# A decoder's stages: first chunk and weight splits moved ahead of the barriers, BitMlp evictions moved to VectorE

## The diff under test

- Routing stage: it also turns the four tiles of the first batch, splits the key and query weights and makes the first projection chunk of the first attention. Its products' results are copied out of PSUM before the normalisation, and the rest of the routing arithmetic (`dve_route`) is run by VectorE behind the barrier, at the start of the attention. The attention's constants and its third and fourth weights are loaded from the routing stage; these two are split ahead of projections 2 and 5 of the first batch. The zero filling of `sorted_x` is issued behind the first batch's copies, in pieces of half a row.
- Second self-attention: its first two weights are split by ScalarE and VectorE in the last four steps of BitMlp, and the third and fourth are loaded there.
- Cross attention: its first three weights, in halves, and the first audio are split by ScalarE and VectorE within the units (0 to 15) of the last batch of the second self-attention, which is taken out of the loop. GpSimd splits no weights any more.
- BitMlp: the evictions of the next batch's turned input go from ScalarE to VectorE; the bias loads wait for the first gathered tokens; GpSimd's bias add waits for VectorE's chain of factors.

```diff
@@ class Start
+        sp.wait_ge(*self.at(self.const, 16 * 4))
+        self.following.sp_constants(sp)
+        self.following.weights.sp_rest(sp)
...
+        for i in range(T):
+            pe.wait_ge(*self.at(self.norm.xn_ready, i + 1))
+            self.following.pe_turn_x(pe, i, None)
+        pe.wait_ge(*self.at(self.copied, 1))
+        self.following.pe_first_chunk(pe)
+
+    def act(self, act):
+        m = self.m
+        act.wait_ge(*self.at(self.const, 16 * 4))
+        act.activation(m.ident16[:], m.ident[:], ACT.Copy).then_inc(self.ident_made, 1)
+        self.following.weights.act(act, 0)
+        for i in range(T):
+            self.following.act_turn_x(act, i, None)
+        self.following.weights.act(act, 1)
...
         ch.put(v.tensor_copy(flat(self.total), m.ps[:, 1, 0:n]))
+        v.tensor_copy(flat(self.rank), m.ps[:, 0, 0:n]).then_inc(self.copied, 1)
+        v.wait_ge(*self.at(self.x_loaded[0], 16))
+        self.norm.dve(v, 0, lambda i: m.x[:, i, :], lambda i: m.xn[:, i, :])
+        for i in range(T):
+            self.following.dve_turn_x(v, i, None)
+        self.following.weights.dve(v, 0)
+        self.following.weights.dve(v, 1)
+
+    def dve_route(self, v):
@@ class Weights
-        if n < self.by_pool:
-            act.wait_ge(*self.at(self.high_done, n + 1))
-            act.activation(self.buf(n), self.buf(n), ACT.Copy, scale=WSCALE).then_inc(self.scaled, 1)
...
-    def pool(self, g, n):
-        g.wait_ge(*self.at(self.scaled, n + 1))
-        g.tensor_tensor(flat(self.m.w[:, n, 1]), flat(self.buf(n)), flat(self.m.w[:, n, 0]), ALU.subtract).then_inc(self.pool_low_done, 1)
@@ class Attention
+    LATER = (2, 5)
     SPLIT = (9, 11, 13)
+    PLAIN_SPLIT = (0, 2, 9)
+    AUDIO = 4
...
+            if self.rope:
+                m.fill(sp)
+            with sp.Fori(1, NB - 1) as b:
                 self.sp_batch(sp, b)
+            if not self.rope:
+                self.weights.wait(sp, len(self.weights.mats) - 1)
+                self.sp_following(sp)
+            self.sp_batch(sp, NB - 1)
...
+    def pe_first_chunk(self, pe):
+        self.of_batch(0)
+        pe.wait_ge(*self.at(self.slot_free[0], self.slot_count(0, 0)))
+        self.pe_proj(pe, 0, 0)
...
+            if self.rope and first_of(b) and n in self.LATER:
+                self.weights.act(act, self.LATER.index(n) + 2)
...
+    def act_next(self, act, u):
+        following = self.following
+        for n, at in enumerate(self.splits()):
+            if 0 <= u - at < 2:
+                following.weights.act(act, n, u - at)
+        if not self.rope and 0 <= u - self.AUDIO < C:
+            following.weights.wait(act, 0)
+            following.act_audio(act, 0, u - self.AUDIO)
+
+    def dve_next(self, v, u):
+        following = self.following
+        for n, at in enumerate(self.splits()):
+            if 0 <= u - 1 - at < 2:
+                following.weights.dve(v, n, u - 1 - at)
+        if not self.rope and u == self.AUDIO + C:
+            following.dve_audio(v, 0)
...
@@ class BitMlp
+        for t in range(T):
+            sp.wait_ge(m.gathered_first[t], 16)
         sp.dma_start(self.b1, row(io["L0_ffn_b1"], INNER)).then_inc(self.const, 16)
...
         self.sp_following(sp)
+        self.following.weights.sp_rest(sp)
...
-            if i == T - 1 and not last:
-                self.act_turn_input(act, b + 1)
...
+        if isinstance(b, int) and b == NB and i < self.following.weights.ahead:
+            self.following.weights.act(act, i)
...
+            for k in range(T):
+                v.wait_ge(*self.at(self.bank_full[k], (b + 1) * (T + 1)))
+                v.tensor_scalar(m.xt[:, 0, :, k * P:(k + 1) * P], tile3(m.ps[:, k, 0:256].bitcast(F16)), -HALF, None, ALU.add).then_inc(self.bank_free[k], 1)
...
+        if isinstance(b, int) and b == NB and 0 < i <= self.following.weights.ahead:
+            self.following.weights.dve(v, i - 1)
...
+            if has(1):
+                g.wait_ge(*self.at(self.factor_chain, (b * T + i) * self.FACTOR))
```

More of the change, by code:

```diff
@@ L29 @@
 ARENA = 27 * 1024 + 600
+ROUTING = 23 * 1024 + 512
 SIGN_PARTS = 8
@@ L260, in act @@
     def act(self, act): pass
[L261 to L264, removed]
     def dve(self, v): pass
@@ L280, in __init__ @@
         s, take = self.sem, m.take
+        m.used = ROUTING
         self.x_loaded, self.const = self.sems("x_loaded", 2, 16), s("const_loaded", 16 * 4)
@@ L291, in __init__ @@
         self.placef, self.expertf = take(NB * T), take(NSLOT)
-        self.zero = m.arena[:, ARENA - D:]
+        self.zero = m.arena[:, ARENA - D // 2:]
         self.own_made, self.counted, self.chain = s("experts_known", 1), s("tokens_counted", 1), s("chain", 60)
+        self.copied, self.ident_made = s("counts_copied", 1), s("ident16_made", 1)
         m.zero_filled, m.x_all = self.at(self.filled, 16), self.at(self.x_loaded[1], 16)
-        m.start_late = self.sp_late
+        m.start_late, m.fill, m.route = self.sp_late, self.sp_fill, self.dve_route
     def sp(self, sp):
@@ L309, in sp_late, with sp_fill @@
         self.load_x(sp, slice(1, NB), self.x_loaded[1])
-        sp.dma_start(self.io["sorted_x"].rearrange("(s p) d -> p s d", p=P),
-                     self.zero.rearrange("p (a d) -> p a d", a=1).broadcast_to([P, NSLOT, D])).then_inc(self.filled, 16)
+    def sp_fill(self, sp):
+        sp.dma_start(self.io["sorted_x"].rearrange("(p s) (h d) -> p (s h) d", p=P, h=2),
+                     self.zero.rearrange("p (a d) -> p a d", a=1).broadcast_to([P, 2 * NSLOT, D // 2])).then_inc(self.filled, 16)
     def pool(self, g):
@@ L331, in dve @@
         v.wait_ge(*self.at(self.const, 16 * 4))
-        v.tensor_copy(m.ident16[:], m.ident[:])
-        ch = Chain(self, self.chain, 60, 0)
+        ch = self.ch = Chain(self, self.chain, 60, 0)
         k = VOCAB_PER_EXPERT
@@ L349, in dve @@
         ch.put(v.tensor_copy(flat(self.total), m.ps[:, 1, 0:n]))
+        v.tensor_copy(flat(self.rank), m.ps[:, 0, 0:n]).then_inc(self.copied, 1)
[6 more added lines that the diff above has]
+    def dve_route(self, v):
+        m, ch, n = self.m, self.ch, NE * NB * T
         for t in range(1, NB * T):
@@ L367, in dve @@
                                           in1=self.base[:, e - 1:e], op0=ALU.mult, op1=ALU.add))
-        ch.put(v.tensor_tensor(flat(self.rank), m.ps[:, 0, 0:n], flat(self.before), ALU.add))
+        v.wait_ge(*self.at(self.copied, 1))
+        ch.put(v.tensor_tensor(flat(self.rank), flat(self.rank), flat(self.before), ALU.add))
         ch.wait(v)
@@ L386, with __init__ @@
 class Weights:
-    def __init__(self, phase, mats, bufs, early, ahead=0, by_pool=0):
-        self.ahead, self.by_pool = ahead, by_pool
+    def __init__(self, phase, mats, bufs, early, ahead=0):
+        self.ahead = ahead
         self.m, self.at, self.mats, self.bufs, self.early = phase.m, phase.at, mats, bufs, early
@@ L398, in __init__ @@
         self.loaded = [phase.sem(f"weight_loaded{k}", 16) for k in range(n)]
-        self.high_done, self.low_done = phase.sem("weight_high", n), phase.sem("weight_low", n - by_pool)
-        self.scaled, self.pool_low_done = phase.sem("weight_scaled", by_pool), phase.sem("weight_low_pool", by_pool)
+        self.high_done, self.low_done = phase.sem("weight_high", 2 * n), phase.sem("weight_low", 2 * n)
     def buf(self, n):
@@ L418, in sp_rest, with act, dve @@
             self.load(sp, n)
-    def act(self, act, n):
+    def act(self, act, n, half=None):
+        c = slice(0, C) if half is None else slice(C // 2 * half, C // 2 * (half + 1))
         act.wait_ge(*self.at(self.loaded[n], 16))
-        act.activation(self.m.w[:, n, 0], self.buf(n), ACT.Copy, scale=WSCALE).then_inc(self.high_done, 1)
-        if n < self.by_pool:
-            act.wait_ge(*self.at(self.high_done, n + 1))
-            act.activation(self.buf(n), self.buf(n), ACT.Copy, scale=WSCALE).then_inc(self.scaled, 1)
[L427 to L430, removed]
-    def pool(self, g, n):
-        g.wait_ge(*self.at(self.scaled, n + 1))
-        g.tensor_tensor(flat(self.m.w[:, n, 1]), flat(self.buf(n)), flat(self.m.w[:, n, 0]), ALU.subtract).then_inc(self.pool_low_done, 1)
+        act.activation(self.m.w[:, n, 0, c], self.buf(n)[:, c], ACT.Copy, scale=WSCALE).then_inc(self.high_done, 2 if half is None else 1)
+    def dve(self, v, n, half=None):
+        c = slice(0, C) if half is None else slice(C // 2 * half, C // 2 * (half + 1))
+        v.wait_ge(*self.at(self.high_done, 2 * n + (2 if half is None else half + 1)))
+        v.scalar_tensor_tensor(out=flat(self.m.w[:, n, 1, c]), in0=flat(self.buf(n)[:, c]), scalar=WSCALE,
+                               in1=flat(self.m.w[:, n, 0, c]), op0=ALU.mult, op1=ALU.subtract).then_inc(self.low_done, 2 if half is None else 1)
     def wait(self, eng, n):
[L437 to L440, removed]
+        eng.wait_ge(*self.at(self.low_done, 2 * (n + 1)))
 def three_passes(pe, out, left, right, cl, cr, start=True, stop=True):
```

(107 more changed lines are left out.)

2 lines of the change are left out of this document (removed).

## What the kernel has to compute

```python
x = x + L0_attn(layernorm(x))            # 16 heads of 32, rotary positions, softmax, out projection
x = x + experts(layernorm(x), tokens)    # expert = token id // 6250; silu(x Wg') * (x Wu') Wd'
x = x + bit_mlp(layernorm(x))            # rms norm, rounding to 255 levels, sign weights, gelu, 2048 wide
x = x + L1_attn(layernorm(x))            # 16 heads, softmax
x = x + L1_xattn(layernorm(x), ctx, mask)  # cross attention onto ctx, then layernorm of the delta
x = x + fp8_linear(layernorm(x))         # input rounded to fp8, 512 x 512 weight
```

## Baseline

| what | value |
|---|---|
| median of 3 runs | 1761.86 us |
| the profiled execution's own time | 1761.23 us |
| its span | 1759.4 us |
| TensorE matmuls busy | 1502.9 us (85%) |
| VectorE busy | 1251.9 us (71%) |
| ScalarE busy | 886.1 us (50%) |
| GpSimd busy | 544.1 us (31%) |
| mean granted TensorE clock | 0.947 |

### Profiler output for the unedited kernel

How to read it: one execution, slowest core, us unless ns; L and a number is a source line. 1 busy time by engine, 2 the same in 40 slices (tenths; PEclk the granted TensorE clock), 3 DMA queues, 4 the chain that set the end, 5 groups by cost and what they waited for, 6 DMA issues and landing times. The chain is left out here.

```text
span 1759.4 us, 26709 instructions
## 1 busy us (share of the span) xinstructions
PE 1502.9 (85%) x8760; PEld 582.2 (33%) x8761; DVE 1251.9 (71%) x1761; ACT 886.1 (50%) x1080; POOL 544.1 (31%) x454
## 2 busy tenths in 40 slices
PE   1789999999859993688688999999979999999948
PEld 1223323233136661344332333333232332324213
DVE  4587897878755555788467778878845776868675
ACT  1336273452713333788744546372756455463735
POOL 0634447354320004422232232323133231414130
PEclk9889999999879997899988999999989999999979
DMA  3710302102313446200031110202222020303002
GB/s 115 255 37 1 73 25 53 43 4 69 111 57 108 143 132 143 43 1 0 1 105 28 27 47 11 62 0 72 95 77 68 24 72 16 80 0 81 21 0 96
DMA packets 80343, 105.38 MB, mean 60 GB/s; under 512 B 14097, under 2 KB 51345, under 8 KB 80145
## 3 DMA queue, kind: packets, MB, share of 16 engines
q1 hardware_dynamic: 76688, 96.10, 18.7%
q0 software_dynamic: 3584, 8.39, 2.3%
HBM read 48.21 MB, written 18.35 MB: 38 GB/s over the span
## 5 line engine op out<-in xcount | busy, mean ns | idle before, releaser
L1179 ACT ACTIVATE arena<-ps 128x1024 f32<-128x1024 f32 x384 | 372.3, 1025 | 115.0 <-PE ps L1030 103.8
L1236 DVE TENSOR_REDUCE arena<-ps 128x2 f32<-128x1024 f32 x256 | 299.7, 1220 | 56.4 <-PE ps L792 56.2
L448 PE MATMUL ps<-xt,w 128*128 128x512 f16 (+1 forms) x1872 | 301.9, 311 | 18.6 <-DVEq L152 9.6
L1030 PE MATMUL ps<-arena 97*128 97x512 f16 (+1 forms) x768 | 215.6, 396 | 12.8 <-ACT arena L1179 8.8
L847 PE MATMUL ps<-arena 128*32 128x512 f32 x1536 | 209.9, 619 | 14.9 <-DVE arena L1271 8.7
L448 PEld LDWEIGHTS ps<-xt,w 128*128 128x128 f16 (+1 forms) x1872 | 152.7, 99 | 159.0 <-issue 55.6
L448 PE MATMUL ps<-w,arena 128*128 128x512 f16 (+1 forms) x804 | 186.5, 382 | 12.8 <-issue 12.8
L1417 DVE TENSOR_TENSOR arena<-arena 128x1024 f32<-128x1024 f32 x128 | 175.9, 1415 | 14.7 <-PE ps L861 13.1
L1677 POOL TENSOR_TENSOR arena<-arena 128x512 f16<-128x512 f32 x96 | 115.2, 1203 | 162.4 <-ACT arena L1159 157.7
L1154 ACT ACTIVATE arena<-ps,arena 128x512 f32<-128x512 f32 x96 | 65.8, 686 | 179.6 <-PE ps L448 170.8
L1531 DVE TENSOR_SCALAR arena<-arena 128x1024 f32<-128x1024 f32 x128 | 106.7, 839 | 67.5 <-ACT arena L1179 67.0
(11 more groups left out here) (219 smaller groups left out, 2015.4 us busy)
## 6 DMA issues: line engine op xcount, KB each, us to landing
arena<-arena SPq DMA_DIRECT2D x576, 64.0 KB, 2.0
raw<-in_ffn_parts SPq DMA_DIRECT2D x16, 512.0 KB, 3.9
raw<-in_ctxT SPq DMA_DIRECT2D x7, 1024.0 KB, 5.3
sorted_x<-arena SPq DMA_DIRECT2D x1, 4864.0 KB, 25.9
arena<-sorted_x SPq DMA_DIRECT2D x19, 256.0 KB, 3.8
sorted_y<-arena SPq DMA_DIRECT2D x19, 256.0 KB, 2.1
out<-x SPq DMA_DIRECT2D x16, 256.0 KB, 2.0
x<-in_x SPq DMA_DIRECT2D x1, 3072.0 KB, 14.3
```

Source lines behind the costliest of these rows:

```text
L448: last = pe.matmul(out, left[l](cl[k]), right[r](cr[k]), start=start and k == 0 and a == 0, stop=stop and k == n - 1 and a == 2)
L1030: last = pe.matmul(self.m.ps[:, j4, :], self.kst[0:R, HG * g + j4, kb * P:(kb + 1) * P], self.qst[0:R, HG * g + j4, :], start=True, stop=True)
L1179: act.activation(self.p(u)[:, 2 * h * S:(2 * h + 2) * S], flat(self.m.ps[:, 2 * h:2 * h + 2, :]), ACT.Exp, scale=SOFTMAX_SCALE).then_inc(s ...
L1236: v.tensor_reduce(self.mx[:, g % 2, j:j + 2, t:t + 1].rearrange("p h t -> p (h t)"), self.slot_banks(item, b), AX.X, ALU.max).then_inc(sel ...
```

## On the chip

Change in run time: -2.4%.

The changed kernel takes 1718.49 us (median of 4 runs, 1714.97 to 1724.42) against 1760.36 us (4 runs, 1758.54 to 1762.23): ratio 0.9757, 95% interval 0.9738 to 0.9775. The profiled executions are 1761.23 us and 1716.46 us, their spans 1759.4 and 1714.5, 44.9 apart. The mean granted TensorE clock rose from 0.947 to 0.958.

What follows compares the result with a forecast made beforehand. The prediction took the kernel to be bound by its joins around the change, where every engine waits for the slowest. Gains of 10, 13, 6 and 0 summed to 29 us, less 1 gave 28: 1734 us, range 1720 to 1747.

Steps and rivals of the forecast that it cites:

- Start of the first attention: Routing into first attention: tokens turned near 23 us, first rotation added 13 us earlier, splits give back 3; gain 10.
- routing occupies VectorE to about 44: Start of the first attention: VectorE does routing arithmetic until about 44 us, then adds the first rotation.
- the two splits moved into the projections: First attention's projections: two weight splits of some 2 us, now inside them, give back about 3 us.
- BitMlp to the second self-attention: Barrier and stretch behind it: splits in BitMlp's last steps and the load ahead save about 9 + 4 us; gain 13.
- Into the cross attention: Barrier idle and cold-clock first products: about 8 + 2 us go, about 4 come back in the last heads; gain 6.
- the last heads: Before the cross attention: some 8 us of ScalarE and 9 of VectorE move in, slack is 5 to 6, about 4 return.
- the steady parts between ... change little: Stretches between the joins: bound by TensorE, VectorE and ScalarE together, claimed to change little.
- the evictions moved to VectorE: BitMlp: evictions going from ScalarE to the busier VectorE cancel against the ones they free; 0 us.
- delayed bias loads: Slow side only: late bias loads hold up BitMlp's start, named with TensorE stalls behind 15 us lost in each of two places.
- Longer unrolled code: Kernel as a whole: longer unrolled code costs 1 us, taken off the summed gain.
- The slow case: Splits in heads and projections, BitMlp evictions and bias loads lose 15 us in each of two places: 1766 us; slower 0.03.

## Afterwards

### Why the prediction was wrong

The direction was right (faster, 1734 us forecast), the size too small: 1718.49 us lies 1.5 us under the range. The main cause of the gain, its largest single part, is the splitting of weights ahead of two barriers instead of behind the last product: with those splits put back behind the last products, the rest of the change in place, the kernel took 1734.07 us, which gives up 15.6 of the 41.9 us. What made the forecast wrong is above all two stretches whose terms were zero, the heads of the first attention's last batch (4.7 measured) and BitMlp (6.9). The gains below are differences between one traced execution of each kernel.

- **Start of the first attention, 10 forecast, 7.5 measured.** The turning of the first tokens starts at 22.16 us instead of 30.08, and the first rotation is added at 46.62 instead of 57.05, 10.4 earlier where 13 were expected. The mis-sized step is "routing occupies VectorE to about 44": it went on to 45.9, as it ran beside GpSimd's products. With the routing arithmetic run ahead of the barrier, where GpSimd is idle, it took 6.2 us instead of 10.2. What the two splits moved into the projections give back was sized at 3 and measured 2.9: nearly all of it is lost at the second of them, where VectorE's low half (2.71 us) meets a GpSimd product (3.31 us) and the gain falls from 10.2 to 7.6.
- **BitMlp to the second self-attention, 13 forecast, 15.9 measured.** Right in mechanism, with the stretch behind the barrier sized too small (4 for 6.3). TensorE's idle at the barrier fell from 10.58 to 0.90 us; with the splits behind the last product again, but none of them on GpSimd, it was 5.81, so about half of this is GpSimd's low halves, as the forecast said. Behind the barrier the attention's first softmax sum comes another 6.3 us earlier. With the splits behind the last product no split waited for a load either, and that sum came only 2.6 us earlier; the other 3.7 came with the short idle, the granted clock being 1.00 over the first 9 us for 0.50, which the forecast had priced at the other barrier alone.
- **Into the cross attention, 6 forecast, 8 measured.** The barrier gave 8.4, the stretch behind it 2.8 (24 products in 5.35 us for 8.11, granted clock 1.00 for 0.67 in 9 us), and the last heads took back 3.1 (4 expected), where VectorE became nearly full: 30.39 of 32 us busy, 26.94 before.
- **Heads of the first attention's last batch, 0 forecast, 4.7 measured.** The failed step is that "the steady parts between ... change little". In the kernel before, a pair sum of VectorE (it adds two units' exponentials, in two halves of 1024 elements) took 5.90 us beside four bias adds of GpSimd; after, it took 2.32. With those four adds left out of the kernel before, the pair sum took 2.32, the heads got 4.1 us shorter, as they did in the changed kernel, and the kernel 4.5 us (1755.83). The change does not aim at this: its timing moved the adds. It is luck in part: in a kernel that splits the expert weights whole, an edit that acts only behind that pair sum, the traced execution had it at 5.93 us again. Whether all executions of the changed kernel (1714.97 to 1724.42) had the short one is not shown; these 4 us are more than the 1.5 by which the time lies under the range. The halved splits that stand in these heads give about 0.6 us.
- **BitMlp, 0 forecast, 6.9 measured.** The forecast let the evictions moved to VectorE cancel out, and rightly: with them back on ScalarE the outputs kept their distance (6.18 and 6.15 us). But it put no price on the two other edits. The bias loads, issued behind the first gathers, bring the first tokens 2.5 us earlier; that had stood on the slow side only, as "delayed bias loads". GpSimd's new wait keeps its add out of VectorE's chain of small operations: without it BitMlp was 4.2 us longer from the first to the thirteenth output, and the kernel took 1722.55 us. From first to last output BitMlp took 130.95 us before, 127.94 after and 132.51 without that wait, so some 1.6 us are lost in between to something that no run shows. It is not the two splits in the last steps: the step from the thirteenth to the fourteenth output grew from 7.06 to 7.99 us, but it took 7.99 as well with these splits behind the last product. Some 1.3 us gained between the first tokens and the first output are explained by no run either.
- **Experts, 0 forecast, 1.7 measured.** No edit is there. With the kernels tried, this stretch moved between 0.3 us shorter and 1.8 us longer against the changed kernel, and in the kernel before without GpSimd's four adds it was as short as in the changed one (170.1 us for 170.2, and 171.9 before); its cause stays open.
- **Longer unrolled code, 1 us of loss forecast.** No row shows it. The terms measured, 7.5, 4.7, 1.7, 6.9, 15.9 and 8.0, add up to 44.7, all of the 44.9 between the spans but the rounding. The clock is no term of its own: the first three batches of the second self-attention kept their length within 0.1 us (36.8 us gained at their start, 36.7 at their end), and it shows only behind a shorter idle.
- **The slow case, given as 1766 us.** Its own numbers, 15 us lost in each of two places on top of 1734, make 1764; nothing here rests on it.

A rule bears on the two collisions: the Trainium skill, page "SBUF — State Buffer", section "SBUF: two separate sides", says that GpSimd and VectorE share a port pair as "an exclusive lock, not a bandwidth split", which a VectorE operation with two SBUF inputs needs against a GpSimd operation that reads SBUF, and which the one that comes first keeps for its whole instruction. The trace agrees that one waits for the other: 5.90 us for 2.32 beside four adds of 4.95 in all. Here VectorE waited for more than one instruction: its addition, begun at 455.35, took 4.76 us for 1.22, until behind the last of the adds.

### What to carry to other kernels

Work that stands behind the last product of a stage costs its whole length at the barrier (here 4.9 us for two splits and 9.8 for three with the audio), and inside the busiest stretch ahead only what exceeds the slack of the fullest engine (here 3.1 us given back for 8.4 and 2.8). When a change shifts GpSimd against VectorE, compare the duration of the same VectorE operation at different places of the trace of before: a pair sum of 5.90 us among ones of 2.32 was a price waiting to be moved. A wait that holds GpSimd's add behind VectorE's chain of small dependent operations can be worth more than the overlap it gives up (4.2 us here), and loads that nobody needs yet go behind the gathers that somebody waits for (2.5 us).

### What the runs showed of the hardware

- GpSimd's additions and products held up VectorE operations of 1, 4 and 1024 elements per partition by up to their own length, not by a share: beside GpSimd operations of 1.27 us, additions of 4 elements took up to 1.19 us (0.17 without) and an operation on 1 element 1.12 (0.16); beside four adds of 4.95 in all, two additions of 1024 elements took 5.90 (2.32).
- It works the other way too: a GpSimd add on one element took 2.44 us for 0.20 while VectorE's pair sum ran. The next collision goes with it: in the five traced executions in which that small add took 2.43 or 2.44 us, the pair sum that started 6 to 7 us later stayed short, and in the two with 0.20 or 0.19 it took 5.90 and 5.93. That the one brings the other is not shown.
- TensorE's granted clock over the 9 us behind a barrier went with the idle in front of it. Into the cross attention it was 1.00 after 1.22 us of idle, 0.67 after 9.57 and 0.72 after 10.02; into the second self-attention 1.00 after 0.90 us, 0.50 after 5.81 and 0.50 after 10.58.
